# A token and attention kernel: Tanh table loaded before the first chunk, spline weights split in two operations a piece, second piece ahead of the first spline's low part

## The edit

ScalarE runs a one-column Tanh on a tile of ones before it waits for the halved bases, so that its Tanh table is loaded then. A piece of the spline weights is no longer scaled in place, cast to float16 and subtracted: one operation scales and writes the float16 high part, a second one scales again and subtracts it. The function that makes the silu and the first spline's low part of a chunk is cut in two, and for chunk 0 the second weight piece stands between the two halves; for the other chunks the order is as before.

```diff
+            act.wait_ge(consts, 6)
+            act.activation(first_sig[:], ones[:, 0:1], ACT.Tanh)
             act.wait_ge(hbase_ready, 1)
             splines(0, -1)
...
                 j = SPLINES[n]
                 flat = "p h e -> p (h e)"
+                w32, high, low = [v.rearrange(flat) for v in (wsp32[:, j], wsp[:, 0, j], wsp[:, 1, j])]
                 dve.wait_ge(wsp_in[j], 16)
-                dve.tensor_scalar(wsp32[:, j].rearrange(flat), wsp32[:, j].rearrange(flat), 0.5 * W_SCALE, None, ALU.mult)\
-                    .then_inc(wsp_step, 1)
-                dve.wait_ge(wsp_step, 2 * n + 1)
-                dve.tensor_copy(wsp[:, 0, j], wsp32[:, j]).then_inc(wsp_step, 1)
-                dve.wait_ge(wsp_step, 2 * n + 2)
-                dve.tensor_tensor(wsp[:, 1, j], wsp32[:, j], wsp[:, 0, j], ALU.subtract).then_inc(wsp_ready, 1)
-
-            def image_parts(k):
+                dve.tensor_scalar(high, w32, 0.5 * W_SCALE, None, ALU.mult).then_inc(wsp_step, 1)
+                dve.wait_ge(wsp_step, n + 1)
+                dve.scalar_tensor_tensor(low, w32, 0.5 * W_SCALE, high, ALU.mult, ALU.subtract).then_inc(wsp_ready, 1)
+
+            def image_silu(k):
 
                 dve.wait_ge(tanh_ready, k + 1)
                 dve.scalar_tensor_tensor(slu[k % 2][:], slu[k % 2][:], 1.0, xc[k % 2][:], ALU.add, ALU.mult)\
                     .then_inc(silu_ready, 1)
+
+            def image_low(k):
 
                 j = SPLINES[0]
                 dve.wait_ge(spline_ready, k * NB + 1)
...
             spline_weights(0)
-            image_parts(0)
+            image_silu(0)
             spline_weights(1)
+            image_low(0)
             spline_weights(2)
...
                 if i < CI:
-                    image_parts(i)
+                    image_silu(i)
+                    image_low(i)
```

## What the kernel has to compute

```python
# tokenizer: x (4, 256, 64, 64) -> 4096 tokens of 256; then 512 text rows
base_out = silu(x_flat) @ W_base.T + b_base
spline = sigmoid(x_flat[..., None] * bases)          # 3 bases a channel
spline_proj = spline.reshape(b, h * w, 3 * c) @ W_spline.T + b_spline
h = concatenate([base_out + spline_proj, txt], axis=1)   # 4608 rows
# linear attention
n = layernorm(h);  q, k, v = split(rmsnorm(n, g_pre) @ w_qkv)
q = softmax(q, features) * SCALE;  k = softmax([mem_k, k], tokens)
h = h + n + rmsnorm((k v^T) q @ w_out + b_out, g_out)
# LSTM over the rows, then prefix and suffix sums weighted by an argmax
h = h + lstm_part(layernorm(h))
```

## Baseline

| | |
|---|---|
| time, median of 3 runs | 647.02 us (645.64 to 683.48) |
| the profiled execution | 648.76 us |
| its span, slowest core (core 4) | 646.8 us |
| spans of the 8 cores | 637.9 to 646.8 us |
| busy share PE, DVE, ACT, POOL | 92%, 74%, 59%, 41% |
| TensorE busy in 0 to 12, 12 to 24, 24 to 34 us | 0.29, 9.91, 10.00 us |
| VectorE busy in the same stretches | 4.69, 10.58, 1.57 us |

### Its profile

How to read it: one execution, slowest core, us unless ns; L and a number is a source line. 1 busy time by engine, 2 the same in 40 slices (tenths; PEclk the granted TensorE clock), 3 DMA queues, 4 the chain that set the end, 5 groups by cost and what they waited for, 6 DMA issues and landing times.

```text
span 646.8 us, 23925 instructions; the slowest of 8 cores (637.9 to 646.8 us)
## 1 busy us (share of the span) xinstructions
PE 596.8 (92%) x9836; PEld 547.3 (85%) x9836; DVE 478.7 (74%) x1653; ACT 382.1 (59%) x1266; POOL 266.4 (41%) x447
## 2 busy tenths in 40 slices
PE   2998999999978976999999999999999999999784
PEld 1686888888867766999999999999999999999633
DVE  5486888788864997777777777777777777777794
ACT  4484888787634896554555455545545545544484
POOL 3458677787783441222222222222222222222285
PEclk9997999999998997999999999999999999999997
DMA  6521011110000000000000000000000000000005
GB/s 160 192 42 32 19 34 34 34 33 3 2 1 0 2 1 1 4 3 4 3 5 3 2 4 4 4 3 4 2 4 3 5 3 3 4 3 4 3 1 149
DMA packets 12400, 13.13 MB, mean 20 GB/s; under 512 B 1656, under 2 KB 11262, under 8 KB 12032
## 3 DMA queue, kind: packets, MB, share of 16 engines
q1 hardware_dynamic: 12288, 11.56, 6.4%
HBM read 9.20 MB, written 2.36 MB: 18 GB/s over the span
## 4 chain that ended last, share of the span: by engine, by line
PE 55%; DVE 2%; issue 1%; POOL 1%; ACT 1%; DVEq 0%; ACTq 0%; POOLq 0%
PE g L1361 28%; PE g L62 26%; PE g L1395 1%; DVE w L1512 1%; DVE inc L1521 0%; DVE inc L1517 0%; POOL sums L1254 0%; POOL sums L1260 0%; DVE cpair L1456 0%; ACT incs L1308 0%; DVE cpair L1451 0%; ACT gi L1273 0%; ACT sums L1313 0%; DVE hop L1461 0%; DVE joint L1506 0%
## 5 line engine op out<-in xcount | busy, mean ns | idle before, releaser
L1361 PE MATMUL g<-hop,whh 128*128 128x64 f16 x6000 | 204.8, 193 | 2.3 <-DVE hop L1461 2.2
L1361 PEld LDWEIGHTS g<-hop,whh 128*128 128x128 f16 x6000 | 196.3, 98 | 5.7 <-DVE hop L1461 2.8
L62 PE MATMUL g<-xr_words,wih 128*128 128x192 f16 (+2 forms) x2064 | 191.7, 246 | 0.3 <-PEq L106 0.3
L62 PEld LDWEIGHTS g<-xr_words,wih 128*128 128x128 f16 x2064 | 166.4, 98 | 0.5 <-issue 0.5
L1273 ACT ACTIVATE gi<-g 128x128 f32<-128x128 f32 x252 | 56.4, 275 | 144.8 <-PE g L1361 140.9
L1187 POOL TENSOR_TENSOR hid<-fo,tc 128x64 f32<-128x64 f32 x144 | 49.4, 364 | 155.5 <-ACT tc L1281 155.5
L1451 DVE SCALAR_TENSOR_TENSOR cpair<-gi 128x64 f32<-128x64 f32 x252 | 49.9, 227 | 80.5 <-ACT gi L1273 80.5
L1456 DVE TENSOR_TENSOR_SCAN cpair<-fo,cpair 128x128 f32<-128x128 f32 x252 | 93.3, 412 | 0.0
L1187 POOL TENSOR_TENSOR warm_h<-fo,tc 128x64 f32<-128x64 f32 x108 | 36.6, 358 | 123.6 <-ACT tc L1281 123.6
L1281 ACT ACTIVATE tc<-cpair 128x64 f32<-128x64 f32 x252 | 65.7, 261 | 30.9 <-DVE cpair L1456 24.0
L697 PE MATMUL g<-wsp,spl_parts 128*128 128x256 f16 x576 | 74.0, 286 | 1.7 <-DVE wsp L879 0.9
(11 more groups left out here) (169 smaller groups left out, 762.1 us busy)
## 6 DMA issues: line engine op xcount, KB each, us to landing
xc<-x SPq DMA_DIRECT2D x16, 256.0 KB, 2.8
out<-inc SPq DMA_DIRECT2D x9, 256.0 KB, 2.7
xr_words<-w_ih SPq DMA_DIRECT2D x1, 1024.0 KB
xr_words<-w_hh SPq DMA_DIRECT2D x1, 1024.0 KB, 8.1
wun_both<-w_spline SPq DMA_DIRECT2D x3, 256.0 KB, 5.7
rows<-txt SPq DMA_DIRECT2D x2, 256.0 KB, 7.3
ekT_both<-w_ih SPq DMA_DIRECT2D x1, 512.0 KB
squares<-w_qkv SPq DMA_DIRECT2D x1, 384.0 KB, 7.7
```

What stands on the lines that cost most here:

```text
L62: return pe.matmul(out[:, g, :, cols], wih[:, wp, kc, m, :], xr[:, xp, kc, l0:l0 + GROUP, k0 + cols.start:k0 + cols.stop], start=(opens an ...
L1361: last = pe.matmul(gates(s, half, m // 2)[:, m % 2, k, :], whh[:, part[0], kc, half * 4 + m, :], hop[:, par, part[1], kc, :], start=False, ...
```

## Measured

Change in run time: -0.41%.

| | before | changed |
|---|---|---|
| time, median | 647.80 us (14 runs) | 644.34 us (14 runs) |
| ratio to before | | 0.9959, 95% interval 0.9941 to 0.9978 |
| profiled execution | 648.76 us | 643.45 us |
| spans of the 8 cores | 637.9 to 646.8 us | 639.2 to 641.5 us |
| mean span of the 8 cores | 641.3 us | 640.6 us |

The kernel is 0.41% faster, about 2.7 us. In some executions the cores of one die ran at a lower granted clock (four of the fourteen of the changed kernel, 655 to 711 us), and the ratios and means of this document leave them out. The table holds a hint: the mean core gains 0.7 us in the profiled executions, the slowest 5.3 us. The time is that of the slowest core, and before the change two of the eight stood out (646.8 and 644.4 us).

What follows compares the result with a forecast made beforehand. Behind the early gaps the prediction took TensorE as the bound. Closing both gaps gave 647.0 - 2.1 = 644.9 us, and 0.4 us for earlier full rate made the forecast 644.5 us, range 641.0 to 647.8 us.

Steps and rivals of the forecast that it cites:

- The table load lies off the path: Start-up: loading ScalarE's Tanh table early (1.28 us) doesn't itself move TensorE's start, which awaits GpSimd's scaling of the base weights.
- The last weight piece some 3 us earlier: Start-up, VectorE: one pass less per spline weight piece and a filled 0.57 us wait end the last piece some 3 us earlier.
- Both idle times of TensorE gone, 2.1 us: Start-up, TensorE: its waits before the second spline matmul block (0.95 us) and first text rows (1.14 us) vanish, 2.1 us.
- The full rate may come earlier; I take 0.4 us: Start-up, TensorE: with fewer gaps full rate may come earlier than the work, each microsecond returning about half; 0.4 us taken.
- I let the gain carry to the end: After start-up: the 2.1 us reach at least the 34th us, TensorE fills the phase, and the gain lasts to the end.

## Afterwards

### Why the prediction was right, and which of its terms was mis-sized

**The main cause.** The kernel gained 0.41% (ratio 0.9959, interval 0.9941 to 0.9978) because VectorE finishes the spline weights 3.25 us earlier, at 11.50 instead of 14.75 us on average over the cores. What carries this is the shorter and better ordered work of VectorE, not the table: with the two operations and the new order but no early table the ratio was 0.9946, with the two operations alone 0.9968, with the table alone 0.9982 and not distinguishable from 1. The mean span of the eight cores, 641.5 us before, was 639.6, 640.4 and 640.8 us in these three kernels. TensorE's first 100 matmuls are through 3.0 us earlier in the mean core. Of this, 1.65 us is the text rows' earlier arrival and 1.35 us is half rate that no longer occurs behind them.

**"The table load lies off the path": right for the path that the prediction names.** It took 1.28 us at 6.00 us before and takes 1.28 us at 0.72 us now; TensorE still starts when GpSimd has scaled the base weights, which wait for their transfer. The Trainium skill, "ScalarE: Activation LUTs", section "What ACT_TABLE_LOAD costs", gives about 1283 ns for the load itself; the trace agrees with 1.28 us. With the early table alone the last weight piece and the text rows came as late as before (14.83 and 18.89 us), yet the mean core took 0.7 us less; why is open.

**"The last weight piece some 3 us earlier": right, 3.25 us.** Part of it is the removed pass: with it alone the piece ended at 13.20 us. The new order brought about 1.1 us more, the early table on top of both about 0.6 us. The passes that stay are also shorter: operations of 0.43 and 0.69 us had taken 0.83 to 1.52 us while GpSimd worked. In seven of the eight cores the shorter chain is through by about the time GpSimd takes up its low parts, and no operation of it takes longer than 0.98 us; in the eighth the weights came at 7.55 us, and its last operation again took 1.52 us.

**"Both idle times of TensorE gone, 2.1 us": right for the core it was read from, too simple for the others.** The wait for the last weight piece had occurred in two cores of eight and is gone in all. The wait for the text rows had occurred in all, 0.55 to 2.40 us, and is gone in five; three keep 0.16, 0.17 and 1.14 us. The rows came 1.65 us earlier and not 3.25, because behind the weights VectorE now waits for transfers (1.86 us for the attention weights in one core) and GpSimd is busy with its low parts until 13.2 to 15.3 us before it takes up the power that the rows need.

**"The full rate may come earlier; I take 0.4 us": the mis-sized term.** It was 1.35 us in the mean core and 5.6 us in the slowest. In the slowest core before, 18 spline matmuls took 4.05 us as late as 27.34 us and the full rate came at 31.5 us; in the changed kernel the same 18 take 2.13 us in every core. The prediction read this as a rate that comes some time after the start, and for the slowest core that is what the trace shows; its size was wrong. The other cores show a second thing: core 7 had been at full rate from 15.0 us, idled 2.40 us for the text rows, and was at half rate from 21.8 to 28.7 us (granted clock 0.51), and core 3 from 18.4 to 21.8 us behind a wait of 1.97 us. When the kernel before was given 90 extra matmuls at the start, so that it entered at full rate, two cores fell back, one of them behind waits of 2.23 and 1.91 us and for so long that its 101st matmul came at 32.6 us; the time was that of before (1.0006, 0.9985 to 1.0027). With all early waits filled by extra matmuls no core fell back behind the text rows. So the idle times cost themselves and, in some cores, a stretch at half rate, and the slowest core sets the time. The Trainium skill, "TensorE: Matmul & The Clock Gate", section "What's actually happening", says that the default state is the throttled one, that activity releases it, and that the point varies by about 500 ns. In the trace of before every core starts at half rate, which agrees, but full rate came 2.8 to 5.8 us behind the first matmul in seven cores and 19.8 us behind it in the slowest: the measured spread is far wider.

How far half rate is worth time by itself is not settled, but what was run speaks against its being the gain of the mean core. With all waits filled the ratio was 0.9988 (0.9967 to 1.0010), neither clearly below 1 nor clearly as large as the mean 1.35 us would give. The mean core took 643.0 us against 643.1 us before, the slowest 646.7 against 647.5 us, where the change without the early table gained 1.9 us in the mean core and 3.3 us in the slowest. The extra matmuls put the first real one off in one core, so their own cost isn't parted from what they save.

**"I let the gain carry to the end": only in part.** From the 101st matmul to the 601st all cores take 59.6 to 59.7 us before and after, so the lead of 3.0 us in the mean core passes through the start of the token phase undiminished; at the end 0.7 us of it is left in the profiled pair. About 0.4 us goes between the 1401st and the 1801st matmul (78.5 us where they took 78.1 us), a stretch that took 77.7 to 78.5 us in the eight kernels profiled (these two and the six variants); its cause is open. Another 0.7 us is given back in the scan: matmuls 2501 to 9001 take 287.8 us where they took 287.1 us. With it come three places in which VectorE waits for nothing that the profile shows, 1.1 us in all against 0.3 us, and both went away (287.2 us) when three one-column operations brought VectorE's count back to that of before. The last 1.1 us is lost between the last matmul and the end (7.9 against 6.8 us on average), where the output is stored. Counted from each core's own start, the last matmuls now begin within 2.1 us of each other and not 9.7 us. In the eight kernels profiled this end tends to be longer the closer the cores are (6.8, 7.0 and 7.2 us at 9.7, 6.3 and 5.2 us; 7.7, 7.6 and 7.9 us at 3.6, 3.1 and 2.1 us), with one off the line (7.8 us at 5.4 us). That fits cores that get in each other's way at the end, but nothing was run to show it.

**Why the sum came out.** Forecast 2.5 us, measured about 2.7 us (0.41% of 647 us). The mean core's start gained 3.0 us instead of 2.5 (2.1 and 0.4), the slowest core's 7.0 us in the profiled pair, and in the mean core about 2.3 us was given back later. The pair overstates the slowest core: the profiled execution before took 648.76 us where others took 643.5 to 650.0 us, and in it one core reached full rate only at 31.5 us. Ten of the changed kernel's fourteen executions lie within 643.0 to 644.9 us. It understates the mean core: over eleven executions the change without the early table left it 1.9 us of gain. Part of the agreement is thus luck: a mis-sized term against a loss that was not forecast.

### What to carry to other kernels

Read a start-up on all cores, not on the slowest: the same program had TensorE first at full rate anywhere from 14.7 to 31.5 us, and a wait of 2.17 us cost one core nothing beside itself, while waits of 1.54 and 2.40 us were followed by half rate and 3.3 us more in another. When only the slowest core's time is in the ratio, look at the mean of the cores too: it told kernels apart that the intervals of the ratios didn't. To shorten a chain of an engine that others wait for, count what each operation takes beside its neighbours as well as alone; here ending before GpSimd took up its low parts brought operations of 1.52 us back to 0.69 us. Keeping TensorE busy with extra matmuls did not replace getting the data ready sooner.

### What the runs showed of the hardware that was not expected

- In the slowest core before, the profile's granted clock reads 1.00 from 6 to 44 us, while its matmuls ran at half of the later rate until 31.5 us (4.05 against 2.13 us for the same 18). In core 7 of the same execution it reads 0.51 from 21.8 to 28.7 us, where the matmuls slow down too. The clock's records in the trace begin with the first rise, at 31.5 us in the one core and 15.0 us in the other. So the figure shows a fall behind the first rise but not the half rate ahead of it; the mean duration of one matmul shows both.
- In a scan of equal steps VectorE has a few waits of 0.16 to 0.38 us for nothing that the profile shows, in one kernel always before the same instructions, in all cores alike. With three VectorE operations fewer ahead of it, the changed kernel had 1.1 us of them between 290 and 600 us, against 0.3 us before and 0.3 us with three operations added back. The scan went with it: 287.6 to 287.8 us on average in the three kernels with fewer operations, 287.0 to 287.3 us in the five with as many as before. What these places are the profile doesn't say.
